# Attention and feed-forward on eight cores: where the feed-forward's results are added

### Which function is being tuned?

```python
x = x + conv_attention(layer_norm_over_channels(x))   # x is (4, 384, 64, 64); 96 channels go through attention,
                                                      # then a 384 x 384 projection with a batch norm
t = to_tokens(x)
w_fc = kron(c_fc_1, c_fc_2)                           # (1536,32) x (1,12): 1536 x 384
w_proj = kron(c_proj_1, c_proj_2)                     # (32,1536) x (12,1): 384 x 1536
t = t + gelu(layer_norm(t) @ w_fc.T) @ w_proj.T
```

### What was edited?

GpSimd adds the results of group 0 alone, and begins only when VectorE has split u of the last group. The results of groups 1 and 2 are eight single products of TensorE, placed at the steps `RESULT_AT` behind an up product each; VectorE adds them, as it adds those of group 3. z has two buffers. The last group's transposes come at steps 6, 8 and 10 instead of 8, 10 and 11.

```diff
-DOWN_AFTER, Z_COPY_AFTER, Z_TURN_AFTER, LAST_TURN_AT = 6, 15, 19, (8, 10, 11)
+DOWN_AFTER, Z_COPY_AFTER, Z_TURN_AT, LAST_TURN_AT = 6, 15, 19, (6, 8, 10)
+RESULT_AT = (32, 33, 34, 38, 42, 43, 44, 45)
-RESULTS_POOL = 2
+RESULTS_POOL = 1
-        zs = wide[:, 3072:3584]
+        zs = [wide[:, 3072:3584], wide[:, 3584:4096]]
             def turn_z(q):
 
                 pe.wait_ge(z_copied, q + 1)
-                if q >= RESULTS_POOL:
...
-                        last = mm(ps[:, result_bank(q, t), 0:C], zs[:, t * P:(t + 1) * P], p2_parts[:, :], start=True, stop=True)
-                        last.then_inc(result_ready, 1)
-                    return
-                if q >= 1:
-                    pe.wait_ge(zt_copied, q)
                 for t in range(TPC):
...
+            def result(n):
+
+                q, t = RESULTS_POOL + n // TPC, n % TPC
+                pe.wait_ge(z_copied, q + 1)
+                if n == 0:
+                    pe.wait_ge(p2_ready, 1)
+                if n < len(TILE_BANKS):
+                    pe.wait_ge(x1_ready, NG * TPC + n + 1 - len(TILE_BANKS))
+                else:
+                    pe.wait_ge(out_dve, n + 1 - len(TILE_BANKS))
+                mm(ps[:, result_bank(q, t), 0:C], zs[q % 2][:, t * P:(t + 1) * P], p2_parts[:, :], start=True, stop=True
+                   ).then_inc(result_ready, 1)
 
             def phase_c():
...
-                    if n >= Z_TURN_AFTER and (n - Z_TURN_AFTER) % JT == 0:
-                        turn_z((n - Z_TURN_AFTER) // JT)
+                    if n == Z_TURN_AT:
+                        turn_z(0)
+                    if n in RESULT_AT:
+                        result(RESULT_AT.index(n))
+                for t in range(TPC):
+                    result((NG - 1 - RESULTS_POOL) * TPC + t)
...
             def copy_z(q):
 
                 act.wait_ge(down_done, (q + 1) * (JT // 4))
-                if 1 <= q <= RESULTS_POOL:
-                    act.wait_ge(zt_ready, q)
-                if q > RESULTS_POOL:
-                    act.wait_ge(result_ready, (q - RESULTS_POOL) * TPC)
-                act.activation(zs[:, :], ps[:, Z_BANK, :], ACT.Copy).then_inc(z_copied, 1)
+                if q == 2:
+                    act.wait_ge(zt_ready, 1)
+                if q == 3:
+                    act.wait_ge(result_ready, TPC)
+                act.activation(zs[q % 2], ps[:, Z_BANK, :], ACT.Copy).then_inc(z_copied, 1)
...
                     normalise(q)
-                    if q >= 2:
-                        copy_zt(q - 2)
+                    if q == 2:
+                        copy_zt(0)
                     split_u(q)
...
             rstd_c(2, 0)
+            rstd_c(3, 1)
+            g.wait_ge(u_split, NG * 4)
             results(0)
-            rstd_c(3, 1)
-            results(1)
```

More of the change, by code:

```diff
@@ L747, in turn_z @@
                 pe.wait_ge(z_copied, q + 1)
-                if q >= RESULTS_POOL:
[L749 to L756, removed]
-                        last = mm(ps[:, result_bank(q, t), 0:C], zs[:, t * P:(t + 1) * P], p2_parts[:, :], start=True, stop=True)
-                        last.then_inc(result_ready, 1)
-                    return
-                if q >= 1:
-                    pe.wait_ge(zt_copied, q)
                 for t in range(TPC):
-                    last = mm(ps[:, TURN_BANK, Z_AT + t * DR:Z_AT + (t + 1) * DR], zs[:, t * P:(t + 1) * P], sum_parts[:, :],
-                              start=True, stop=True)
+                    last = mm(ps[:, TURN_BANK, Z_AT + t * DR:Z_AT + (t + 1) * DR], zs[q % 2][:, t * P:(t + 1) * P],
+                              sum_parts[:, :], start=True, stop=True)
                 last.then_inc(zt_ready, 1)
+            def result(n):
[9 more added lines that the diff above has]
+                   ).then_inc(result_ready, 1)
             def phase_c():
                 products = chain(*(project(q) for q in range(1, NG)))
-                for n in range(NG * JT + Z_TURN_AFTER - JT + 1):
+                for n in range(NG * JT + DOWN_AFTER + 9 - JT):
                     q, j = divmod(n, JT)
```

### What does the profiler show before the change?

The page is one execution under the profiler, slowest core; times in us unless marked ns, Lnnn a source line. Parts: engine busy times, 40 slices in busy tenths (PEclk is TensorE's granted clock), DMA queues, the critical chain, the costliest instruction groups (busy, mean ns, idle before and its releaser), DMA issues.

```text
span 276.6 us, 5900 instructions; the slowest of 8 cores (272.2 to 276.6 us)
## 1 busy us (share of the span) xinstructions
PE 237.0 (86%) x2230; PEld 164.6 (60%) x2230; DVE 204.0 (74%) x543; ACT 189.5 (69%) x297; POOL 165.4 (60%) x139
## 2 busy tenths in 40 slices
PE   0257878879898999999999999997999998996784
PEld 0146536767665776678776787785788544442132
DVE  0795989972888878878888778871557997999133
ACT  2039473783369888989899898959855575757560
POOL 0057453686019499997989879896575010576600
PEclk9999999986999999999999999997999999999799
DMA  2999997000000000340003300033006100011233
GB/s 72 273 273 280 286 220 114 1 1 2 0 0 2 2 0 5 51 65 2 2 2 57 59 2 0 4 60 57 2 2 98 16 2 0 4 46 68 90 124 129
DMA packets 13820, 17.13 MB, mean 62 GB/s; under 512 B 3456, under 2 KB 12928, under 8 KB 13792
## 3 DMA queue, kind: packets, MB, share of 16 engines
q1 hardware_dynamic: 11392, 13.54, 18.8%
q0 software_dynamic: 2112, 3.15, 7.0%
q10 hardware_dynamic: 288, 0.07, 0.1%
HBM read 10.46 MB, written 3.15 MB: 49 GB/s over the span
## 4 chain that ended last, share of the span: by engine, by line
PE 62%; DVE 11%; issue 9%; POOL 7%; ACT 6%; DMA 2%; ACTq 0%; DVEq 0%; POOLq 0%
PE ps L600 9%; PE ps L707 7%; PE ps L547 7%; PE ps L630 6%; PE ps L633 5%; PE ps L635 5%; PE ps L637 5%; PE ps L584 3%; PE ps L741 3%; PE ps L732 3%; DMA ident<-in_ident 2%; PE ps L757 2%; DVE mxp L1254 2%; PE ps L556 2%; ACT vq L893 2%
## 5 line engine op out<-in xcount | busy, mean ns | idle before, releaser
L1590 POOL TENSOR_TENSOR pool<-pool 128x1024 f16<-128x1024 f32 x45 | 97.6, 2195 | 32.5 <-ACT pool L968 32.2
L1249 DVE TENSOR_REDUCE mxp<-ps 128x1 f32<-128x512 f32 x96 | 64.6, 690 | 12.8 <-PE ps L547 11.0
L968 ACT ACTIVATE pool<-ps 128x1024 f32<-128x1024 f32 x56 | 57.2, 1036 | 1.5 <-PE ps L600 1.5
L964 ACT ACTIVATE pool<-ps 128x1024 f16<-128x1024 f32 x45 | 46.5, 1032 | 12.8 <-PE ps L600 12.8
L633 PE MATMUL ps<-vs,pool 128*128 128x97 f16 x360 | 52.5, 208 | 0.4 <-DVEq L1178 0.4
L635 PE MATMUL ps<-vs,pool 128*128 128x96 f16 x360 | 52.4, 209 | 0.0
L637 PE MATMUL ps<-vs,pool 128*128 128x97 f16 x360 | 52.3, 207 | 0.0
L1006 ACT ACTIVATE pool<-ps,gelu_scale 128x512 f32<-128x512 f32 x48 | 31.1, 692 | 20.1 <-PE ps L732 20.1
L635 PEld LDWEIGHTS ps<-vs,pool 128*128 128x128 f16 x360 | 35.4, 98 | 6.8 <-issue 0.3
L633 PEld LDWEIGHTS ps<-vs,pool 128*128 128x128 f16 x360 | 35.1, 98 | 5.7 <-POOL pool L1590 0.9
L600 PE MATMUL ps<-qs,ks 99*128 99x512 bf16 x112 | 33.6, 381 | 3.7 <-ACT pool L968 2.7
(11 more groups left out here) (179 smaller groups left out, 462.0 us busy)
## 6 DMA issues: line engine op xcount, KB each, us to landing
xtok<-in_xtok SPq DMA_DIRECT2D x7, 768.0 KB, 14.1
xtok<-shift_row POOLq DMA_DIRECT2D x4, 768.0 KB, 6.8
out<-xtok SPq DMA_DIRECT2D x3, 768.0 KB, 3.6
wide<-in_x SPq DMA_DIRECT2D x8, 192.0 KB, 13.2
xtok<-in_xtok SPq DMA_DIRECT2D x4, 192.0 KB, 7.0
out<-xtok SPq DMA_DIRECT2D x4, 192.0 KB, 1.9
wp_raw<-in_w_proj_t SPq DMA_DIRECT2D x1, 576.0 KB, 8.3
fc_raw<-in_fc_t SPq DMA_DIRECT2D x3, 192.0 KB, 9.3
```

The costliest lines, as they stand in the source:

```text
L964: act.activation(p_hi[:, i % RING, :].rearrange("p (h n) -> p h n", h=KPU), scores, ACT.Exp, scale=SCALE).then_inc(high_act, 1)
L968: act.activation(p32[:, i % RING, :].rearrange("p (h n) -> p h n", h=KPU), scores, ACT.Exp, scale=SCALE).then_inc(exp_done, 1)
L1249: v.tensor_reduce(mxp[:, t, c:c + 1], ps[:, MAX_BANKS[n % 2], :], AX.X, ALU.max).then_inc(mx_free, 1)
L1590: g.tensor_tensor(p_lo[:, i % RING, :], p32[:, i % RING, :], p_hi[:, i % RING, :], ALU.subtract).then_inc(low_pool, 1)
```

### How fast was the old version?

| | |
|---|---|
| time, median of 3 runs | 277.37 us (276.59 to 277.42) |
| profiled execution, time | 278.45 us |
| profiled execution, span of the slowest core | 276.6 us (cores: 272.2 to 276.6) |
| busy: PE, DVE, ACT, POOL | 86%, 74%, 69%, 60% |
| 222 to 277 us, busy: PE, DVE, ACT, POOL | 44.84, 36.15, 30.63, 18.52 us |

### What was predicted before the run?

It took TensorE to set the pace once the split was sooner. The last group's start 2.2 us earlier plus 0.6 us net behind it made 2.8 us, rounded up: 277.4 - 3.0 = 274.4 us, range 272.6 to 276.4 us.

### What happened to the run time?

The kernel now needs 1.2% less time.

| | before | after |
|---|---|---|
| time, median (lowest to highest) | 277.38 us (276.59 to 277.42, 4 runs) | 274.29 us (272.78 to 274.69, 4 runs) |
| ratio to before, 95% interval | | 0.9877 (0.9836 to 0.9918) |
| profiled execution, time; span of the slowest core | 278.45; 276.6 us | 274.61; 272.8 us |
| spans of the other seven cores | 272.2 to 276.4 us | 268.9 to 270.6 us |

A forecast was written before the change was run, and what follows sets the result against it.

The forecast's parts named there:

- The split is slow because of GpSimd: VectorE's split of the last group: four steps fall back once GpSimd's results come behind it, about 2.4 us off the path.
- the fold beside GpSimd's first results: VectorE's 1.33 us fold beside GpSimd's first results: a further 0.7 us gained, split done near 253.3 instead of 256.4 us.
- TensorE is then the later one: Last group's turn: three results of 0.69 us each, less z's old turn (0.8 us), put TensorE there at about 254.6 us.
- The 0.85 us stop of TensorE at 230 us: TensorE's stop at 230 us: if the last group's sooner turns take it away, TensorE comes half a microsecond earlier.
- the forecast of the last group's start: Start of the last group on TensorE, at its turn of u: about 2.2 us earlier.
- TensorE's clock is kept behind the turn: Stretch behind the last group's turn: granted clock, 0.77 before, is kept with little idle time ahead; 1.3 us gained.
- a fifth product: Tail of TensorE behind the last turn: one more result product comes in, costing 0.69 us.
- the single products: Tail: the block of four results becomes single products, same 2.75 us on TensorE; with fifth result and clock 0.6 us net.
- The slower way: Single results wait for VectorE's additions and hold up products, five times 0.8 us; about 278.5 us; chance of slower 0.07.

### Why was the prediction right?

The time forecast was 274.4 us, and 274.29 us was measured, against 277.38 us before (ratio 0.9877, 0.9836 to 0.9918). That the two lie 0.1 us apart is partly luck: the forecast summed to 3.0 us where the traces show 3.74 us, and the slowest core's time happened to fall by 3.1 us. The mechanism is what was right. **The main cause is that GpSimd no longer works beside VectorE's split of the last group.** The split is the step in which VectorE splits the folded tokens u into f16 parts; TensorE's turn of the last group waits for it. With GpSimd's order alone changed in the kernel before, that turn came 3.25 us sooner and TensorE's last block of results 4.74 us sooner; with GpSimd put back beside the split in the changed kernel, the four steps of the split went from 0.22 to 0.29 us each to 0.75 to 0.94 us, and TensorE stood 1.12 us again. The order alone won only 0.8 us of time (277.2 against 277.99 us), because GpSimd's second group then ended late and the stores behind it ran on; the time came down because TensorE took over that group as well.

Over phase C, counted in the timelines of all cores from TensorE's first turn of u, the parts add up to the 3.74 us by which TensorE's last block of results moved (each "turn" below is the last group's):

| part | us | from |
|---|---|---|
| GpSimd's results behind the last split, up to the turn | -3.25 | that order alone in the kernel before: 42.98 to 39.73 |
| group 1's three products ahead of the turn, for one turn of z | +1.21 | changed kernel with the old transposes (40.94) less that order alone (39.73) |
| the last group's transposes sooner | -1.01 | changed kernel with them back at the old steps: 40.94 against 39.93 |
| clock kept behind the turn | -1.49 | 14.42 us from turn to last block before, 12.93 us with the order alone, the same products; granted clock of the 7.5 us behind the turn 0.77 and 1.00 |
| the fifth product, and single products for a block | +0.80 | 13.73 us after, against 12.93 us; of it 0.10 us for the single products |

Point by point:

- *The split is slow because of GpSimd; it falls back by 2.4 us, the fold beside GpSimd's first results by 0.7 us, 3.1 us in all.* Right. With GpSimd's order alone changed, the split's four steps ran from start to end in 0.89 instead of 3.39 us, they started 0.74 us sooner, and the split's end came 3.24 us sooner.
- *TensorE is then the later one; three products less a turn of z cost it about 1.3 us.* Right: 1.21 us, and no idle time stands ahead of the turn, which came 1.27 us behind the split's end.
- *The 0.85 us stop of TensorE at 230 us, which the sooner transposes may take away, is worth half a microsecond* (part of it in the 2.2 us, part in rounding 2.8 up to 3.0 us). Too small. The sooner transposes are worth 1.01 us, more than the stop itself. All of it arrives at the end: with the transposes back at the old steps the last turn and the last block both came 1.01 us later, and so did the last split, since VectorE, too, waits for TensorE's turns of u. This term is most of what the forecast of the last group's start (2.2 us sooner) missed: it started 3.05 us sooner.
- *TensorE's clock is kept behind the turn, 1.3 us; a fifth product costs 0.69 us; the single products bring little, 0.6 us net.* Right: 1.49 us less 0.80 us, 0.69 us net. With group 2's four results as one block again, the last block of results came 0.10 us sooner than with single products.
- *The slower way: products wait one by one for VectorE's additions, which GpSimd slows.* It did not come. The additions read PSUM and took 0.56 us each beside GpSimd as behind it, and the eight single products ran without idle time in front of them.

That the time fell by 3.1 us and the trace by 3.74 us is no contradiction: the time is that of the slowest of eight cores, which enter phase C about 4 us apart, and its interval spans 2.3 to 4.5 us. The median core's span fell by 3.7 us (from 273.9 us, over 13 later runs of the kernel before, to 270.2 us).

What the prediction did not ask is why TensorE takes group 1 at all. On TensorE it is a loss: 1.21 us ahead of the turn and about 0.7 us behind it. With both groups left on GpSimd behind the split, GpSimd ended at 267.13 us, the stores queued up, the span ran on for 6.20 us behind the last addition, and the time was 277.2 us; with group 1's results left out it was 273.25 us and that stretch 2.3 us, though TensorE's last block stood at the same place. Two microseconds on TensorE buy back about four at the end.

### What carries over to other kernels?

Before work is given to GpSimd, look at what VectorE does beside it and whether that lies on the path: the same instructions there took three to four times as long here (a cast 0.88 instead of 0.22 us), and the profile shows it as a longer busy time, not as a wait. Work moved behind the critical step must still end early enough for its store, and for the stores that are issued in order behind it. Where the metric is the slowest of several cores, measure a change from an event inside the stage, on all cores: here that told 0.1 us apart, where the times of four runs could not tell one microsecond.

### What did the runs show of the hardware?

- VectorE's steps beside GpSimd grew by 0.5 to 0.7 us each, somewhat less than one of GpSimd's spreads (3.29 us for four, 0.82 us each): casts from 0.22 to 0.88 us, a subtraction from 0.28 to 0.94 us, and in the kernel before a fold from 0.60 to 1.33 us. Additions with one input in PSUM did not grow (0.56 us beside GpSimd and behind it). The Trainium skill, page "SBUF — State Buffer", section "Who interferes with whom", says that VectorE and GpSimd share a pair of SBUF ports: an instruction of VectorE in a two-port mode, which its copies and casts can enter, contends with GpSimd and the one that issues second is blocked for a whole instruction; one with two SBUF inputs contends with a GpSimd instruction that reads SBUF; one with at most one SBUF input outside such modes does not contend. The traces here agree with it on all three kinds, as far as they go: no row names the mode of a cast, nor the port that an instruction waited for.
- TensorE's clock fell behind one stop and not behind another ahead of the same turn. After 3.09 us of idle time in the kernel before, the granted clock of the next 7.5 us was 0.77, so part of it ran at 1.2 GHz; after 1.12 us in the changed kernel without GpSimd's wait it was 1.00 (2.4 GHz) over 8.3 us. In the kernel before the cores differ in which products behind the stop ran slow, and their way from the turn to the last block in length (14.1 to 14.9 us). On the longest, core 0, the turn took 0.66 us and the three up products behind it 1.46 us; on the shortest, core 4, 0.42 and 0.94 us. Why, no run shows.
